# Transformer block with a recurrent gate: the first position table loaded in two halves, and the second batch turned ahead of the first batch's plain norm

### What does this kernel compute?

```python
def block(xn, ...):                       # xn = layernorm(x), x: (32, 256, 128)
    q, k, v = split((layernorm(xn) * ln1_g + ln1_b) @ in_proj_w.T + in_proj_b, 3)
    scores = einsum('bhqd,bhkd->bhqk', q, k) / sqrt(8) + mask[None]   # mask: -inf above the diagonal, rel_pos below
    o = einsum('bhqk,bhkd->bhqd', softmax(scores), v)
    h = xn + o @ out_w.T + out_b
    s = h + relu((layernorm(h) * ln2_g + ln2_b) @ w1.T + b1) @ w2.T + b2
    xr = mu_r * xn + (1 - mu_r) * x_prev; xk = mu_k * xn + (1 - mu_k) * x_prev  # x_prev: one token earlier
    g = silu(sigmoid(xr @ W_r.T) * (square(relu(xk @ W_k.T)) @ W_v.T))
    return x + s * g
```

### What was edited?

The first table is loaded in two transfers of two heads each, with the tokens of the third batch between them, and the second table goes ahead of the weights for values and gate. DVE takes the statistics of the third batch ahead of the maxima of step 0 instead of behind them. On PE and ACT batch 1 is turned ahead of the plain norm of batch 0, with other banks (`XN0_BANK`, `QK_BANK`, `V_BANK`). The first queries are made and taken over in two halves of 128 tokens. ACT takes over the queries and keys of batch 1 ahead of the first exponentials. On POOL `differences(0)` moves from step 0 to step 2, and the last keys of batch 1 from step 2 to step 3; its first root waits for its own argument alone. The diff, without the declarations of the new semaphores:

```diff
@@ -269,9 +272,9 @@
             return (WHOLE_GROUPS + grp) * GROUP + j
 
         XH_BANK = ["psB0", "psQ", "psP", "psP"]
-        XN0_BANK = ["psP", "psQ", "psP", "psP"]
-        QK_BANK = [None, "psQ", "psB1", "psB1"]
-        V_BANK = ["psP", "psP"]
+        XN0_BANK = ["psB0", "psQ", "psP", "psP"]
+        QK_BANK = [None, "psP", "psB1", "psB1"]
+        V_BANK = ["psQ", "psP"]
         MIX_K_BANK = ["psP", "psP"]
         MIX_R_BANK = ["psQ", "psB1"]
         MIX_Y_BANK = ["psQ", "psB1"]
@@ -286,7 +289,7 @@
         TILE_DOWN_BANK = {1: "psS1", 0: "psS3"}
 
         def q_source(b):
-            return bank["psQ" if b == 0 else QK_BANK[b]][:, 0:SEQ]
+            return bank[QK_BANK[b]][:, 0:SEQ]
 
         def k_source(b):
             return bank["psB1"][:, 0:SEQ] if b == 0 else bank[QK_BANK[b]][:, SEQ:2 * SEQ]
@@ -316,11 +319,13 @@
             load_x(0)
             sp.dma_start(cst[:, 0:C_MIX], consts[:, 0:C_MIX]).then_inc(s_cqk, 16)
             load_x(1)
-            load_rel(0)
+            sp.dma_start(relA[:, 0:GROUP // 2], rel_qk[:, 0:GROUP // 2]).then_inc(s_relA[0], 16)
             load_x(2)
+            sp.dma_start(relA[:, GROUP // 2:GROUP], rel_qk[:, GROUP // 2:GROUP]).then_inc(s_relA0b, 16)
             load_x(3)
+            load_rel(1)
             sp.dma_start(cst[:, C_MIX:C_MLP], consts[:, C_MIX:C_MLP]).then_inc(s_cmix, 16)
-            for grp in range(1, GROUPS):
+            for grp in range(2, GROUPS):
                 load_rel(grp)
             sp.dma_start(cst[:, C_MLP:C_ALL], consts[:, C_MLP:C_ALL]).then_inc(s_cmlp, 16)
             for b in range(LAST):
@@ -443,7 +448,7 @@
             pool.wait_ge(s_vfill, 1)
 
             for i in (1, 0):
-                pool.wait_ge(s_lna, 1)
+                pool.wait_ge(s_lna1 if i else s_lna, 1)
                 nc.gpsimd.tensor_tensor(rstd[:, i, 0], lna[:, i, 0], neghalf[:, i, 0], ALU.pow).then_inc(s_rstd, 1)
 
 
@@ -462,13 +467,14 @@
                     norm2(s // GROUPS - 1)
                 less_max(s)
                 if s == 0:
-                    differences(0)
                     power(2, BATCHES, 3)
                 if s == 1:
                     norm0(2)
                     keys_apart(1, 0, 1)
                 if s == 2:
+                    differences(0)
                     norm0(3)
+                if s == 3:
                     keys_apart(1, 1, GROUPS)
                 if s == 5:
                     square(0)
@@ -507,21 +513,29 @@
 
                 act.wait_ge(s_xhps, b + 1)
                 if b:
-                    act.wait_ge(s_xn0ps, b + 1)
+                    act.wait_ge(s_xn0ps, b if b == 1 else b + 1)
                 nc.scalar.activation(xn1T[:, b], bank[XH_BANK[b]][:, 0:SEQ], ACT.Identity, scale=col(C_G1),
                                      bias=col(C_L1)).then_inc(s_xn1T, 1)
 
             def turned0(b):
                 act.wait_ge(s_fill, 2)
-                act.wait_ge(s_xn0ps, b + 1)
+                act.wait_ge(s_xn0ps, 2 - b if b < 2 else b + 1)
                 nc.scalar.activation(xn0T[:, b, 1:SEQ + 1], bank[XN0_BANK[b]][:, SEQ:2 * SEQ],
                                      ACT.Copy).then_inc(s_xn0T, 1)
 
             def queries(b):
                 act.wait_ge(s_qps, b + 1)
-                if b:
-                    act.wait_ge(s_kaps, b + 1)
+                act.wait_ge(s_kaps, b + 1)
                 nc.scalar.activation(qT[:, b], q_source(b), ACT.Identity, scale=QSCALE, bias=bqs[:]).then_inc(s_q, 1)
+
+            def first_queries():
+
+                act.wait_ge(s_qps0, 1)
+                nc.scalar.activation(qT[:, 0, 0:TILE], bank["psQ"][:, 0:TILE], ACT.Identity, scale=QSCALE,
+                                     bias=bqs[:]).then_inc(s_q0, 1)
+                act.wait_ge(s_qps, 1)
+                nc.scalar.activation(qT[:, 0, TILE:SEQ], bank["psP"][:, 0:TILE], ACT.Identity, scale=QSCALE,
+                                     bias=bqs[:]).then_inc(s_q, 1)
 
             def keys(b):
                 nc.scalar.activation(kT[:, b], k_source(b), ACT.Identity, bias=col(C_BK)).then_inc(s_kT, 1)
@@ -618,16 +632,19 @@
             act.wait_ge(s_cqk, 16)
             turned(0)
             act.wait_ge(s_bq, 1)
-            queries(0)
+            first_queries()
             act.wait_ge(s_kaps, 1)
             act.wait_ge(s_first, 1)
             keys(0)
             for s in range(WHOLE_GROUPS):
                 g = s - TURN_LAG
                 if s == 0:
-                    turned0(0)
                     turned(1)
                     turned0(1)
+                    turned0(0)
+                if s == 1:
+                    queries(1)
+                    keys(1)
                 if s == 4:
                     turned(3)
                     turned0(3)
@@ -648,24 +665,21 @@
                     if s == 10:
                         relu_k(1)
                     exponentiate(g, 1)
-                if s == 1:
-                    queries(1)
-                    keys(1)
                 if s == 8:
                     tanh_y(0)
                 if s not in THIRD_BY_VECTOR:
                     less_max(s, 2, s_less2)
-                if s == 1:
-                    act.wait_ge(s_fill, 5)
-                    values(0)
                 if s == 4:
                     relu_k(0)
                 if s == 8:
                     hidden(0, 0)
-                if g >= 0 and s % 2 == 0:
+                if g >= 0 and s % 2 == 0 or s == 1:
                     exponentiate(g, 2)
                 less_max(s, 3, s_less3)
-                if s % 2 == 1:
+                if s == 1:
+                    act.wait_ge(s_fill, 5)
+                    values(0)
+                elif s % 2 == 1:
                     exponentiate(g, 2)
                 if s == 2:
                     turned(2)
@@ -720,7 +734,9 @@
             def norm_args(b0, b1):
                 dve.wait_ge(s_mv, b1)
                 v = mv[:, b0:b1, :, 1]
-                nc.vector.tensor_scalar(lna[:, 1, b0:b1], v, BOTH_SCALE, BOTH_OFFSET, ALU.mult, ALU.add)
+                ins = nc.vector.tensor_scalar(lna[:, 1, b0:b1], v, BOTH_SCALE, BOTH_OFFSET, ALU.mult, ALU.add)
+                if b0 == 0:
+                    ins.then_inc(s_lna1, 1)
                 nc.vector.tensor_scalar(lna[:, 0, b0:b1], v, EPS, None, ALU.add).then_inc(s_lna, 1)
                 nc.vector.tensor_scalar(negmean[:, b0:b1], mv[:, b0:b1, :, 0], -1.0, None,
                                         ALU.mult).then_inc(s_negmean, 1)
@@ -767,6 +783,8 @@
                 g, j = n // GROUP, n % GROUP
                 if g < GROUPS and j == 0:
                     dve.wait_ge(s_relA[g], 16)
+                if g == 0 and j == GROUP // 2:
+                    dve.wait_ge(s_relA0b, 16)
                 if g >= 2:
                     dve.wait_ge(s_turned, UNITS * (g - 1))
                 dve.wait_ge(s_sps, n + 1)
@@ -943,6 +961,8 @@
             first_keys(0, 1)
             dve.wait_ge(s_rstd, 3)
             norm1(1)
+            token_stats(2)
+            token_means(2)
             for s in range(WHOLE_GROUPS):
                 for j in range(GROUP):
                     row_max(s * GROUP + j)
@@ -961,10 +981,8 @@
                 if s == 10:
                     gate_down(0)
                 if s == 0:
-                    for b in range(2, BATCHES):
-                        token_stats(b)
-                    for b in range(2, BATCHES):
-                        token_means(b)
+                    token_stats(LAST)
+                    token_means(LAST)
                     norm_args(2, BATCHES)
                 if s == 1:
                     dve.wait_ge(s_rstd, 4)
@@ -1035,7 +1053,7 @@
 
             def turn_normed(b):
                 if b:
-                    ps = claim(XH_BANK[b], (s_xn1T, b + 1), (s_xn0T, b + 1))
+                    ps = claim(XH_BANK[b], (s_xn1T, b + 1), (s_xn0T, b if b == 1 else b + 1))
                 else:
                     ps = claim(XH_BANK[b], (s_xn1T, b + 1))
                 pe.wait_ge(s_xh, b + 1)
@@ -1044,21 +1062,28 @@
                 ins.then_inc(s_xhps, 1)
 
             def turn_normed0(b):
-                ps = bank[XN0_BANK[b]] if b else claim(XN0_BANK[b], (s_xn0T, 1))
+                ps = bank[XN0_BANK[b]] if b else claim(XN0_BANK[b], (s_xn0T, 2))
                 pe.wait_ge(s_xn0[b], 1)
                 for t in range(TT):
                     ins = turn(ps[:, SEQ + t * TILE:SEQ + (t + 1) * TILE], xn0[:, b, t])
                 ins.then_inc(s_xn0ps, 1)
 
             def project_qk(b):
-                if b == 0:
-                    claim("psQ", (s_q, 1))
-                    claim("psB1", (s_first, 1), (s_kT, 1))
-                else:
-                    claim(QK_BANK[b], (s_q, b + 1), (s_kT, b + 1))
+                claim(QK_BANK[b], (s_q, b + 1), (s_kT, b + 1))
                 pe.wait_ge(s_xn1T, b + 1)
```

(22 more changed lines are left out.)

### What does the profiler show before the change?

The page is one execution under the profiler, slowest core; times in us unless marked ns, Lnnn a source line. Parts: engine busy times, 40 slices in busy tenths (PEclk is TensorE's granted clock), DMA queues, the critical chain, the costliest instruction groups (busy, mean ns, idle before and its releaser), DMA issues.

```text
span 99.1 us, 2864 instructions; the slowest of 8 cores (97.2 to 99.1 us)
## 1 busy us (share of the span) xinstructions
PE 90.8 (92%) x961; PEld 68.9 (70%) x961; DVE 74.9 (76%) x385; ACT 64.8 (65%) x149; POOL 67.1 (68%) x93
## 2 busy tenths in 40 slices
PE   5967869899999999999999999999999999799970
PEld 1325448586777779777776896797788897688960
DVE  4484698899796849999999788752696999484470
ACT  5023286799976976878978784698717764846500
POOL 7568599979533759894797797759605579932820
PEclk9998599999999999999999999999999999999999
DMA  2989995000000000000000000000100100000011
GB/s 57 149 157 255 341 345 223 20 0 0 0 3 7 0 0 10 0 0 0 3 7 0 0 0 10 0 0 0 60 0 0 53 0 13 0 0 0 0 57 56
DMA packets 3215, 4.52 MB, mean 46 GB/s; under 512 B 256, under 2 KB 2432, under 8 KB 3200
## 3 DMA queue, kind: packets, MB, share of 16 engines
q1 hardware_dynamic: 3200, 4.34, 15.4%
HBM read 3.81 MB, written 0.52 MB: 44 GB/s over the span
## 4 chain that ended last, share of the span: by engine, by line
PE 74%; DVE 10%; ACT 5%; issue 4%; DMA 3%; POOL 1%; ACTq 0%; POOLq 0%; DVEq 0%
PE psB L1025 20%; PE psQ L1155 7%; PE psS L1118 6%; PE psP L1194 6%; DVE score L774 5%; PE psS L1212 5%; PE psS L1115 5%; PE psQ L1253 3%; DMA xin<-in_x 3%; PE psS L1185 2%; PE psP L1025 2%; PE psS L1285 2%; PE psQ L1185 2%; PE psP L1185 2%; PE psP L1076 2%
## 5 line engine op out<-in xcount | busy, mean ns | idle before, releaser
L774 DVE CUSTOM_DVE_ANT_0 score<-psS,relA 128x128 f32<-128x128 f32 x96 | 27.7, 352 | 6.1 <-PE psS L1118 6.1
L1025 PE MATMUL psB<-cst,score 128*128 128x128 f32 x192 | 27.6, 280 | 0.8 <-ACT prob L599 0.7
L1025 PEld LDWEIGHTS psB<-cst,score 128*128 128x128 f32 x192 | 20.7, 141 | 8.7 <-issue 5.7
L377 POOL TENSOR_TENSOR score<-negmax,score 128x256 f32<-128x256 f32 (+1 forms) x24 | 19.3, 826 | 8.9 <-DVE negmax L774 8.8
L568 ACT ACTIVATE prob<-psB 128x512 f32<-128x512 f32 x36 | 20.2, 595 | 6.8 <-PE psB L1025 6.8
L560 ACT ACTIVATE score<-score,negmax 128x128 f32<-128x128 f32 (+1 forms) x40 | 15.5, 453 | 2.2 <-DVE negmax L774 2.2
L386 POOL TENSOR_TENSOR score<-negmax,score 128x512 f32<-128x512 f32 (+1 forms) x8 | 6.5, 826 | 6.8 <-DVE negmax L847 6.8
L599 ACT ACTIVATE prob<-psB 128x512 f32<-128x512 f32 x12 | 6.6, 595 | 6.6 <-PE psB L1025 6.6
L847 DVE CUSTOM_DVE_ANT_0 score<-psS,relA 128x256 f32<-128x256 f32 (+1 forms) x32 | 9.3, 354 | 1.9 <-PE psS L1212 1.9
L354 POOL TENSOR_TENSOR kM<-kT,cst 128x768 f32<-128x768 f32 (+2 forms) x5 | 7.3, 1467 | 2.7 <-ACT kT L527 2.7
L1155 PE MATMUL psQ<-prob,vst 128*32 128x256 f32 (+1 forms) x192 | 9.0, 329 | 0.0
(11 more groups left out here) (145 smaller groups left out, 168.3 us busy)
## 6 DMA issues: line engine op xcount, KB each, us to landing
relA<-in_rel_qk SPq DMA_DIRECT2D x4, 512.0 KB, 9.7
cst<-in_consts SPq DMA_DIRECT2D x1, 704.0 KB, 9.9
xin<-in_x SPq DMA_DIRECT2D x4, 128.0 KB, 5.8
out<-yo SPq DMA_DIRECT2D x3, 128.0 KB, 1.9
cst<-in_consts SPq DMA_DIRECT2D x1, 256.0 KB, 8.8
cst<-in_consts SPq DMA_DIRECT2D x1, 200.5 KB, 3.9
out<-yo SPq DMA_DIRECT2D x2, 64.0 KB, 2.1
```

Of the source, the lines that this page charges most:

```text
L377: ins = nc.gpsimd.tensor_tensor(rows, top, rows, ALU.subtract)
L774: ins = nc.vector.tensor_tensor_reduce(out=score[:, g % 2, j, keys], in0=bank[f"psS{j}"][:, keys], in1=relA[:, n % HEADS, SEQ - (t + 1) * ...
L1025: return nc.tensor.transpose(dst, src, ident)
```

### What were the times without the change?

| what | value |
|---|---|
| time, median of 3 runs | 102.21 us (99.84 to 103.8) |
| profiled execution, its time | 100.9 us |
| its span on the slowest core (core 1) | 99.1 us |
| spans of the 8 cores | 97.2 to 99.1 us |
| PE busy | 90.8 us (92%) |
| DVE busy | 74.9 us (76%) |
| ACT busy | 64.8 us (65%) |
| POOL busy | 67.1 us (68%) |
| chain that ended last, share of PE | 74% |

### What happened to the run time?

About level: a run takes 0.44% more time than it did.

The changed kernel takes 100.48 us (median of 11 runs, 100.06 to 104.04), the kernel before, run beside it, 100.22 us (11 runs, 99.78 to 103.8). The ratio is 1.0044 with a 95% interval of 1.0023 to 1.0066: a little slower, and clear of the noise. In some executions single cores, or a whole die, get a lower TensorE clock and the time is mostly 1 to 4% longer; such runs are left out of the ratios, and the first three runs of before (median 102.21 us) held two of them.

What follows compares the result with a forecast made beforehand. PE, nearly always busy after the first 16 us, was taken as the bound. Saving 0.8 us (0.5 to 1.1) gives 100.1 us from the profiled 100.9, 101.4 from the median 102.21; between them 100.8, range 98.8 to 102.8 us.

Steps and rivals of the forecast that it cites:

- PE's 1.04 us of idle: Opening, ahead of batch 1's queries and keys: PE waits until ACT empties both halves of the reused bank.
- the scores of step 1 come 0.7 to 0.9 us earlier: Opening, PE: another bank plus batch 1 turned first were to bring these scores forward by that much.
- the queries in halves: Opening, first queries split: at most 0.2 us of the 0.47 us row, the second half following later on ACT.
- being turned first: Opening, batch 1 ahead of batch 0's two turns: scaled norm earlier by an estimated 0.3 to 0.5 us.
- the other bank: Opening, projection of batch 1: it needs only the scaled norm emptied, about 0.35 us less waiting.
- VectorE keeps up: Opening, DVE: 1.77 us idle before the first maxima takes one batch's statistics; step 1's maxima come about as much earlier.
- PE's wait for VectorE near 18 us: PE at 18.37 us: its 0.47 us wait for DVE stays and moves with the earlier maxima.
- The way to the slower side: Step 1: value weights late, PE stands over 2 us, kernel 102.7 us; slower by over 2% had chance 0.07.
- What the opening saves should reach the end: After the first 16 us: PE nearly always busy, so the 0.8 us saved carries through; little comes from elsewhere.

Runs made afterwards that it cites:

- second execution: The changed kernel run once more, unaltered, beside the variant with the keys held behind the mixes: 100.63 us, 1.0007 of the kernel before.

### Why was the prediction wrong?

The prediction was 0.8 us faster, 100.8 us in a range of 98.8 to 102.8 us. The time of 100.48 us lies in the range, which says little, as the range is wider than the effect and hangs on a first median of 102.21 us where the 11 runs gave 100.22. Against the kernel before, 100.22 us beside it, the change costs 0.44% (0.23 to 0.66%) instead of saving.

The main cause is a GpSimd instruction that the change moved: the product that makes the last keys of batch 1 now runs beside VectorE's product of heads and reciprocal sums in step 3, and holds it from 0.29 to 1.48 us. That instruction stands in the chain: the heads, the two mixes and the next four row maxima follow it on VectorE, and PE waits for them, so that the way from the scores of step 4 to those of step 5 takes 5.37 us instead of 4.12 (medians of 8 cores). Variants with GpSimd's work in other places show the two side by side: with the VectorE product at 0.29, 0.90, 1.03 and 1.48 us that way takes 4.12 to 4.18, 4.73, 4.92 and 5.37 us. The cure settles it: with the same GpSimd product started only after VectorE's second mix, and nothing else changed, the kernel took 99.58 us against 100.63 for the changed kernel beside it, and 0.9888 (0.9818 to 0.9957) of the kernel before.

Point by point:

- *PE's 1.04 us of idle ahead of the queries and keys of batch 1 shrinks, and the scores of step 1 come 0.7 to 0.9 us earlier.* Right in size: the idle is 0.59 us, and the scores of step 1 start 0.72 us earlier (12.30 instead of 13.02 us, medians of 8 cores). The parts came out otherwise. Counted from the first projection, on core 5, the first scores come 0.31 us earlier by the queries in halves (forecast: at most 0.2), the scaled norm of batch 1 another 0.19 us by being turned first (forecast: 0.3 to 0.5), and the projection another 0.23 us by the other bank (forecast: 0.35). That they add up to the forecast is partly luck.
- *VectorE keeps up, because one batch's statistics go into its 1.77 us of idle ahead of the first maxima.* Right on core 5, where the first maxima start at 9.94 us instead of 10.20. These 1.77 us were read on core 1, where the granted clock was 0.50 (1.2 GHz) from 10 to 12 us, having fallen between 8 and 10 us with PE busy for 1.38 us; on core 5, with a granted clock of 1.00, the idle was 1.10 us, still enough. On core 0 the tokens of the third batch had not landed, VectorE waited 0.99 us for them and the first maxima came 0.58 us later than before (10.61 and 10.03 us); its scores of step 4 start at 25.07 us instead of 25.14. In the second execution of the changed kernel four cores waited 0.6 to 0.9 us for these tokens. So the opening brings less on some cores, and the time is that of the slowest.
- *Left out there:* much of VectorE's gain came from another place. The differences on GpSimd used to run beside the norm's argument and hold it, 0.50 us for a 0.17 us instruction. By step 4 the scores were 0.83 us earlier (24.33 instead of 25.16 us, medians of 8 cores), 0.64 in a second execution (24.52); with both GpSimd products put back the norm's argument takes 0.89 us and only 0.29 us is left (24.87). So moving the differences was good for the opening, and a forecast that does not count it was right in size up to step 4 partly by luck.
- *PE's wait for VectorE near 18 us stays and moves along.* Right: 0.43 instead of 0.53 us on core 5.
- *The way to the slower side is that the weights for the values come too late behind the table.* Not in the first profiled execution, where PE goes from the turned scores to the values of step 1 without a wait. In the second it waited 0.40 us for them on one core, far from the 2 us feared, and that core's scores of step 4 start at 24.44 us, ahead of the median of 24.52.
- *What the opening saves should reach the end, and little can come from elsewhere.* This is the step that failed. The diff moves two GpSimd products, the differences to step 2 and the last keys to step 3, and the prediction gave them no term in the sum. The differences stretch the scaled norm of batch 3 by 0.74 us, which costs next to nothing: on core 5 PE takes 4.79 us from the scores of step 3 to those of step 4 with it and 4.80 without, and 0.06 us more in the step behind. The keys stretch the next product by 1.19 us, which costs all of that: 1.19 + 0.06 = 1.25 us. The sum is then 1.25 - 0.83 = 0.42 us slower, and 0.44% of 100.2 us is 0.44. So close a fit is partly chance, since the opening scatters: with the second execution's 0.64 us the sum is 0.61 us.

The hold could be seen before the change. On core 5 of the kernel before, the product of heads and sums, the same work each time, takes 0.29, 0.67, 1.23 and 0.29 us in its first four places (24.89, 33.66, 43.19 and 51.93 us). What the holds that both kernels share cost was not tested.

### What carries over to other kernels?

A GpSimd instruction off the critical path can still lengthen a critical VectorE instruction that runs beside it. Before moving one, look at what VectorE does in the new slot: in this kernel row maxima with one input in PSUM run beside it unhurt (0.28 and 0.42 us with and without a GpSimd product beside them), while products of two SBUF tiles and plain scalings from SBUF to SBUF stand still until a GpSimd product, subtraction or difference is done (0.29 us becomes 1.48). Beside GpSimd's power of 1.10 us the scalings kept their length. The sign in a profile is not idle time but one instruction, in a row of equal ones, that takes several times its usual length; and the cure may be a wait, if it moves the product into a slot where VectorE does not mind.

### What did the runs show of the hardware?

- A held VectorE instruction counts as busy, and ends shortly after the GpSimd instruction does: the product of heads and reciprocal sums 0.15 us after it (24.04 + 1.47 = 25.51 and 24.18 + 1.48 = 25.66 us), and by the same 0.15 us where the GpSimd product had begun 0.71 us ahead of it.
- A GpSimd subtraction holds it too: with the keys put back in step 2 alone, one that had begun 0.16 us ahead (23.87 us, to 24.91) held the product of heads and reciprocal sums from 24.03 to 25.06 us. Not every GpSimd instruction holds: beside a power of 128 by 4 elements that took 1.10 us (7.06 to 8.16 us) two VectorE scalings kept 0.60 us (6.96 to 7.56 us). Why that one does not is open.
- A small VectorE instruction is held as well: one of 128 by 4 elements took 0.89 us instead of 0.17 beside the differences, with these put back in step 0.
- Being held for 0.74 us cost 0.06 us where VectorE had the time (the scaled norm of batch 3: VectorE waited 0.50 us for PE's values product soon after it in the kernel before, and does not wait now), while being held for 1.19 us where it had none cost PE all of it. Over eight profiled executions, of seven kernels, the way from the scores of step 4 to those of step 5 is, within 0.01 us, 4.12 us plus the stretch of the one product, and 0.05 or 0.06 us more where the scaled norm is stretched.
